# Other places for GpSimd's residual sums, the second half of values and the last exponential in a pipelined audio tower

**Profiler page.** How to read it: one execution, slowest core, us unless ns; L and a number is a source line. 1 busy time by engine, 2 the same in 40 slices (tenths; PEclk the granted TensorE clock), 3 DMA queues, 4 the chain that set the end, 5 groups by cost and what they waited for, 6 DMA issues and landing times.

```text
span 628.5 us, 9490 instructions
## 1 busy us (share of the span) xinstructions
PE 537.3 (85%) x3344; PEld 441.9 (70%) x3344; DVE 444.2 (71%) x1239; ACT 234.6 (37%) x619; POOL 68.4 (11%) x67
## 2 busy tenths in 40 slices
PE   1637588969998999999999999899989998959896
PEld 1425476848776977787877887687779776847676
DVE  5777577577877887888778887788778573853240
ACT  1124022621465145702581157214651457013611
POOL 0010011002020022002100301030201220020000
PEclk9987598688999999999999999999999999977699
DMA  8421000010001000000001000100000000000001
GB/s 215 143 63 38 0 2 1 1 37 2 1 1 37 18 3 2 21 17 18 0 0 37 18 0 0 37 18 0 0 0 19 1 1 1 2 19 1 1 7 31
DMA packets 8217, 12.73 MB, mean 20 GB/s; under 512 B 1896, under 2 KB 6722, under 8 KB 8189
## 3 DMA queue, kind: packets, MB, share of 16 engines
q1 hardware_dynamic: 8189, 12.37, 7.3%
HBM read 10.07 MB, written 2.30 MB: 20 GB/s over the span
## 4 chain that ended last, share of the span: by engine, by line
PE 58%; DVE 21%; ACT 12%; issue 6%; DMA 1%; POOL 1%; DVEq 0%; ACTq 0%; SPq 0%; POOLq 0%
PE xb L1163 8%; PE yb L1078 7%; PE zb L1078 7%; PE xb L1108 5%; PE yb L1340 5%; ACT probs L967 3%; PE xb L1117 3%; ACT w_sq L892 2%; PE xb L1078 2%; DVE dw L401 2%; DVE nr L557 2%; ACT w_s L891 2%; DVE w_sq L508 2%; PE xb L1144 2%; DVE junk L516 2%
## 5 line engine op out<-in xcount | busy, mean ns | idle before, releaser
L815 POOL TENSOR_TENSOR rs<-ve,half 125x3 f32<-125x3 f32 (+1 forms) x32 | 33.4, 1045 | 529.3 <-DVE ve L366 451.7
L383 DVE SCALAR_TENSOR_TENSOR dw<-x_in,w_dw_sb,dw 96x750 f32<-96x750 f32 x84 | 79.0, 990 | 0.2
L1078 PE MATMUL xb<-xhT,w_qkv_sb 96*128 96x376 f32 x288 | 64.0, 368 | 4.8 <-DVE xhT L468 3.4
L1078 PE MATMUL yb<-n2T,w_sb 96*128 96x376 f32 x288 | 60.2, 350 | 4.2 <-DVE n2T L703 3.2
L1078 PEld LDWEIGHTS xb<-xhT,w_qkv_sb 96*128 96x128 f32 x288 | 52.7, 206 | 11.3 <-DVE xhT L468 6.8
L1163 PE MATMUL xb<-scratch,w_sq 128*125 128x192 f32 x288 | 52.7, 346 | 5.2 <-ACT scratch L903 5.2
L1163 PEld LDWEIGHTS xb<-scratch,w_sq 128*125 128x125 f32 x288 | 51.3, 202 | 5.8 <-DVE scratch L530 5.8
L1078 PEld LDWEIGHTS yb<-n2T,w_sb 96*128 96x128 f32 x288 | 49.1, 191 | 6.9 <-DVE n2T L703 4.2
L1340 PE MATMUL yb<-w_sb,gelu 128*125 128x192 f32 x252 | 48.7, 336 | 5.3 <-ACT probs L967 5.3
L1340 PEld LDWEIGHTS yb<-w_sb,gelu 128*125 128x125 f32 x252 | 40.3, 187 | 10.5 <-ACT probs L967 6.5
L972 ACT ACTIVATE probsT<-zb 125x384 f32<-125x384 f32 x48 | 26.4, 549 | 24.0 <-PE zb L1274 24.0
(11 more groups left out here) (190 smaller groups left out, 1122.1 us busy)
## 6 DMA issues: line engine op xcount, KB each, us to landing
x_in<-in_x SPq DMA_DIRECT2D x8, 567.0 KB, 4.2
out<-res_f SPq DMA_DIRECT2D x7, 281.2 KB
probsT<-in_w_qkv SPq DMA_DIRECT2D x1, 576.0 KB, 7.1
w_out_sb<-in_w_out SPq DMA_DIRECT2D x1, 576.0 KB
w_sb<-in_w SPq DMA_DIRECT2D x1, 576.0 KB
probsT<-in_w SPq DMA_DIRECT2D x1, 576.0 KB, 4.2
rows_sb<-in_rows SPq DMA_DIRECT2D x1, 504.0 KB
dft_n_sb<-in_dft_n SPq DMA_DIRECT2D x1, 493.5 KB
```

What stands on the lines that cost most here:

```text
L383: ins = dve.scalar_tensor_tensor(out=dw[0:C, c, :], in0=src, scalar=w_dw[:, c, k:k + 1], in1=dw[0:C, c, :], op0=ALU.mult, op1=ALU.add)
L815: pool.tensor_tensor(out_[:], in_[:], half3[:] if len(in_.shape) == 3 else half3[:, 0, :], ALU.pow).then_inc(rs.sem, 1)
L1078: ins = mm(o, a[:, k], b[:, l], start=start and k + l == 0, stop=stop and k == 1)
```

**Timings so far.**

- median of three runs: 632.99 us (630.13 to 634.43)
- profiled execution: 630.36 us, span 628.5 us
- TensorE matmul busy: 537.3 us (85%)
- TensorE weight load busy: 441.9 us (70%)
- VectorE busy: 444.2 us (71%)
- ScalarE busy: 234.6 us (37%)
- GpSimd busy: 68.4 us (11%)
- chain that ended last: PE 58%, DVE 21%, ACT 12%, issue 6%, POOL 1%

**Task.**

```python
h = tok(x)          # depthwise conv, pointwise, relu, max over pairs, real part of fft2, layernorm
# token-statistics attention, on layernorm(h):
w = (x @ w_qkv) by heads;  w_normed = w / norm over tokens
Pi = softmax(sum(w_normed * w_normed, -1) * temp)          # over tokens
dots = einsum('bhn,bhnd->bhd', Pi / (sum Pi + 1e-8), w * w)
h = h + (-(w * Pi) / (1 + dots)) @ w_out + b_out
# routed block, on layernorm(h):
normed = _ln(hidden, g1, b1); scores = sigmoid(normed @ Wr + br)
idx = the 15% of tokens with the lowest scores             # these get softmax attention,
merged = where(idx, attention(normed) @ Wo + bo, (normed + scores * pooled) @ Wm + bm)
h1 = hidden + merged
h = h + h1 + gelu(_ln(h1, g2, b2) @ W1 + bf1) @ W2 + bf2
```

**Change tried.** Three orders are altered; no arithmetic is. GpSimd's two residual sums leave the end of its step and stand at its head, behind a wait for the transposed scores of `q` (the product that the rank comparisons read); `res_f` is made for `r` there, one step later than before. On ScalarE the sixth exponential goes ahead of the fifth squares. On TensorE both halves of values, with three down products between them, go ahead of the first spread product.

```diff
             def step(p, q, r, w):
+                if q is not None:
+                    pool.wait_ge(*sb_ready.of(q))
+                elif r is not None:
+                    pool.wait_ge(*n2_done.of(r))
+                if r is not None:
+                    residual(r)
+                if q is not None:
+                    residual_row(q)
                 if p is not None:
                     power(p, ln1[3], ln1[2], ve1, rs1)
...
                     power(p, rs34, ve34, ve3, rs3)
-                if q is not None:
-
-                    pool.wait_ge(*h2_done.of(q))
-                    pool.wait_ge(*hz_done.of(q))
-                    if not first(q):
-                        pool.wait_ge(*stored.before(q))
-                    pool.tensor_tensor(res_f[:], res_q[:], h2[:], ALU.add).then_inc(h12_done.sem, 1)
-                if p is not None:
-                    pool.wait_ge(*h1_done.of(p))
-                    if not first(p):
-                        pool.wait_ge(*h12_done.before(p))
-                    pool.tensor_tensor(res_q[:], res[:], rows[:, 7:8, :].to_broadcast([P, T, D]), ALU.add).then_inc(hz_done.sem, 1)
...
                 for j in range(IT):
-                    if middle:
+                    if middle and j < IT - 1:
                         exponentials(q, j)
+                    if middle and j == IT - 2:
+                        exponentials(q, IT - 1)
                     if front:
                         squares(p, j)
...
-                for c in range(CT):
-                    if middle:
-                        values(q, c)
-                    if last and front:
-                        for j in range(3 * c, 3 * c + 3):
-                            forward_down(r, 1, j)
-                    if front:
-                        spread(p, 2 * c)
-                        spread(p, 2 * c + 1)
+                if middle:
+                    values(q, 0)
+                if last and front:
+                    for j in range(3):
+                        forward_down(r, 1, j)
+                if middle:
+                    values(q, 1)
+                if front:
+                    spread(p, 0)
+                    spread(p, 1)
+                if last and front:
+                    for j in range(3, IT):
+                        forward_down(r, 1, j)
+                if front:
+                    spread(p, 2)
+                    spread(p, 3)
```

More of the change, by code:

```diff
@@ L815, in power, with residual, residual_row @@
                 pool.tensor_tensor(out_[:], in_[:], half3[:] if len(in_.shape) == 3 else half3[:, 0, :], ALU.pow).then_inc(rs.sem, 1)
-            def step(p, q, r, w):
+            def residual(b):
+                pool.wait_ge(*h2_done.of(b))
+                pool.wait_ge(*hz_done.of(b))
+                if not first(b):
+                    pool.wait_ge(*stored.before(b))
+                pool.tensor_tensor(res_f[:], res_q[:], h2[:], ALU.add).then_inc(h12_done.sem, 1)
+            def residual_row(b):
+                pool.wait_ge(*h1_done.of(b))
+                if not first(b):
+                    pool.wait_ge(*h12_done.before(b))
+                pool.tensor_tensor(res_q[:], res[:], rows[:, 7:8, :].to_broadcast([P, T, D]), ALU.add).then_inc(hz_done.sem, 1)
+            def step(p, q, r, w):
+                if q is not None:
[6 more added lines that the diff above has]
+                    residual_row(q)
                 if p is not None:
```

**After the run.** Change in run time: -2.9%.

The changed kernel takes 613.58 us (median of four runs, 609.72 to 617.42) against 632.75 us before (four runs too): a ratio of 0.971 (95% interval 0.967 to 0.975). The four runs lie in two pairs, two near 610 us with a mean granted TensorE clock of 0.927 and two near 617 us with 0.914. The granted clock is the share of TensorE's full clock, 2.4 GHz, that it was allowed; from 556.8 to 574 us of the kernel before it is 0.50, the lower of its two levels, 1.2 GHz.

The account below looks back on a forecast made before the run. TensorE was taken to set the pace, waiting now and then for VectorE or ScalarE. Batch boundaries 9 us plus step middles 7 us, about 16 from 633, gave 618 us with a little lost to clock; 8 in 10 between 611 and 628.

Parts of the forecast that it names:

- VectorE is held off by GpSimd while both read SBUF alone: Third norm's last step at batch end: GpSimd's residual sums stretch three VectorE instructions to 3.25 us; moved, they end 2.2 us earlier.
- Nothing is lost at the rank comparisons: Sums moved beside the rank comparisons, which take an operand from PSUM, do not hold them off; nothing charged.
- the strongest rival: Rank comparisons are held off by 2.83 us a batch, more than the 2.5 won; about 635 us; no separate chance given.
- The wait of the next batch's spectrum for the second sum: After the moved sums: the next spectrum may wait 0.2 us for the second sum, off TensorE's path.
- TensorE can use only its idle 1.31 us: Batch end: of the norm's 2.2 us, TensorE gains only its idle 1.31 us, having other products up to then.
- seven boundaries: Seven batch boundaries, where TensorE regains its idle 1.31 us at each: 9 us in total.
- 1.2 us for the middle of a step: Mid-step: 1.2 us won from TensorE's 0.89 us and VectorE's 0.83 us waits, six times: 7 us.
- A little lost to a lower clock: Whole kernel: a little of the 16 us gain is lost to a lower clock, leaving 618 us.

**Why the prediction was right, and where it was short.**

The forecast was 618 us with a range of 611 to 628; 613.58 us was measured, from 632.75. The mechanism held, but two of its sizes were too small, and the number owes something to luck (see the clock below). The main cause is that GpSimd's two residual sums no longer run beside the last step of the third norm. It accounts for 1.69 of the 3.14 us that a steady batch became shorter (66.56 to 63.42 us): with the sums moved alone, a batch took 64.87 us. The second half of values, moved alone ahead of TensorE's spread products, gave 0.93 us a batch, and the last exponential, moved alone ahead of ScalarE's fifth squares, 0.45. The three add up to 3.07.

**VectorE is held off by GpSimd while both read SBUF alone: right for the sums.** SBUF and PSUM are the two memories in which the kernel's tiles lie; TensorE's products land in PSUM. The norm's three instructions have two operands in SBUF. Two of them met a sum and took 1.38 and 1.63 us, the third took 0.41; without the sums each takes 0.41. With the sums left at the head of GpSimd's step but without the wait that delays them, they fell on the norm again, the three took 3.25 us, and a batch gained nothing from the move (65.20 us, where the other two parts alone would give 65.18). A further sum, put beside the spectrum norm, stretched one instruction there from 0.41 to as much as 1.57 us. The Trainium skill, SBUF — State Buffer, "Who interferes with whom", says that a VectorE instruction with two SBUF inputs contends with a GpSimd instruction that reads SBUF, and that one with at most one SBUF input, outside the two-port modes, does not. For the sums these runs agree on both sides: 1.38 and 1.63 against 0.41 us for the norm, and 0.34 us for the rank comparisons with or without a sum beside them. For the powers they do not: a power reads SBUF too, and beside it VectorE's instructions with two SBUF operands stayed at 0.41 us (the last section has the rows).

**Nothing is lost at the rank comparisons: right.** They read one operand from PSUM, and those of 125 columns took 0.34 us each in both kernels. So the strongest rival, that the sums hold off the rank comparisons for 2.83 us a batch and the time ends at 635 us, did not come about. The wait of the next batch's spectrum for the second sum was put at 0.2 us and is 0.50; in the chain of work that ended last, no piece from 270 to 340 us is GpSimd's.

**"TensorE can use only its idle 1.31 us": this step was short.** The step said that of the norm's 2.2 us only the time in which TensorE stood idle before the norm's transposes would come back. From the start of the first up product (feed-forward) to the products that transpose the scores for the rank comparisons TensorE took 301.33 - 288.96 = 12.37 us before and 293.25 - 282.63 = 10.62 after: 1.75 us less. The wait cost more than the idle time in its row: without it the transposes begin 0.15 us before the products ahead of them end (283.79 against 282.63 + 1.31), and the next group starts 0.64 us after them instead of 0.79. The weight load of the transposes now starts 0.17 us before them (283.62 us), where before it started together with them (291.60); that this is the reason is likely, but only argued. With the sums moved alone, the seven intervals between the eight batches became 11.5 us shorter (470.5 to 459.0 us), where seven boundaries were put at 9.

**1.2 us for the middle of a step: the mechanism held, the size is 1.4.** The step said that the earlier exponential wins part of TensorE's wait of 0.89 us before the down products, and the earlier second half of values VectorE's 0.83 us of waiting for the third spread product. As forecast, only part of the 0.89 us was won: a new wait of 0.60 us for the token norms stands one stage later, since ScalarE's sixth squares, from which they are made, end as late as before. The second half of values gave 0.93 us a batch, a little more than the 0.83.

**"A little lost to a lower clock": too little for half of the runs.** Two runs took 610 us with a mean granted clock of 0.927, two took 617 us with 0.914, and the median lies between the pairs. The first two lie below the range; five runs of the kernel before at the same 0.927 took 631.3 to 634.0 us, so some 22 us were won there, where 16 were forecast. By the batches alone the profiled execution, one of the two, gained 18.7 us. That the median comes out inside the range is luck in part: steps sized too small met a loss of clock that was also put too small.

The clock also goes with what the parts lost when they were timed one by one. The sums moved alone took 624.16 us, the values 632.05 and the exponential 635.81, against 631.60 before: 3 us won in all, where the three together won 19. In the profiled runs with one part the last 340 products ran at a granted clock of 0.66 to 0.73 instead of 0.82 and took 84.2 to 90.0 us instead of 77.7, so the end cost 6.5 to 12.3 us more than before, against 2.7 to 10 us won in six steady batches. Those profiled runs are slower than their medians by 3 to 4 us, so a middling run lost less. Why each order met the ends differently stays open, and so does why the exponential alone is 4 us slower as a whole.

**What to carry to other kernels.**

Look at what VectorE does while GpSimd runs a large elementwise instruction. Here, with two SBUF operands on both sides, a sum of 1.4 us stretched a VectorE instruction of 0.41 us to as much as 1.63; the remedy was to let GpSimd wait for a stretch in which VectorE reads PSUM. A wait of TensorE on the critical chain can be worth more than its idle time: here 1.75 us against 1.31. When parts of a change are timed one at a time in a kernel whose ends run partly at the lower clock level, compare the steady batches in the trace as well as the whole, or a real gain of half a per cent to one per cent will be read as none.

**What the runs showed of the hardware that was not expected.**

A mean granted clock that differs by one or two hundredths outweighed a part's gain: with the second half of values moved alone, worth 5.6 us in six steady batches, nine of the ten runs went from 628.4 us at 0.924 to 636.8 at 0.912 (the tenth, 1741.94 us, is unexplained). And GpSimd's powers do not hold VectorE off as its sums do: in the changed kernel the power of the third norm runs from 280.30 for 1.42 us, while VectorE's three instructions with two SBUF operands from 280.12 take 1.07 us in all, 0.41 each, as in the other seven batches. Timeline after, the two rows:

```profile
280.12 1.07 DVE L550 SCALAR_TENSOR_TENSOR nr<-res,ag,rows_sb 125x192 f32<-125x192 f32 x3
...
280.30 1.42 POOL L815 TENSOR_TENSOR rs<-ve,half 125x6 f32<-125x6 f32 x1 [5.62 <-DVE ve L546]
```

The power writes 6 elements in each partition in that time, the sum 576; whether that is the reason is not shown.
